# Clustering and table order changed, and spare matmuls on TensorE, in a two-layer transformer kernel on one core

## What was changed

1. Clustering: the lanes 2 and 3 of a tile are multiplied first and have an event of their own, and the member sums lag by four tiles instead of two, with four buffers for the step function.
2. Clustering table: the three parts are written once instead of twice; two small matmuls a block turn them to partitions 0 to 47 and 64 to 111, and the copies into `wt` (112 rows, zeroed once a sequence) need no mask.
3. Cluster tables: the table of quad `g - 1` is worked out after the 32 best of quad `g` are found, while ScalarE computes quad `g`'s exponentials.
4. `keep_busy` issues 128x512 bf16 matmuls whose result nothing reads: 9 in each normalisation, 5 after each output product.

```diff
-ROWS = PARTS * CPAD
+PART_ROWS = PARTS * PATTERNS
+ROWS = 64 + PART_ROWS
+STEP_BUFFERS = 4
...
+                for second, event in ((1, s["second_ready"]), (0, s["first_ready"])):
+                    for g in range(QUADS):
+                        for p in range(2):
...
+                            for lane in range(2 * second, 2 * second + 2):
+                                last = nc.tensor.matmul(out, ohp[...], wt[...], start=(lane % 2 == 0), stop=(lane % 2 == 1))
+                    last.then_inc(event, 1)
...
-                        last = nc.tensor.transpose(flat(turned_at(half)[:, b]), flat(parts[:, half * 8 + b]), m["identb"][:])
+                        for hh in range(2):
+                            last = nc.tensor.matmul(flat(turned_at(half, hh)[:, b]), flat(parts[:, half * 8 + b]),
+                                                    m["identb"][:].rearrange("p (i q c) -> p q i c", i=2, q=2)[:, hh], start=True, stop=True)
...
+                for st in range(TILES):
+                    assign(it, st)
+                    if st >= STEP_BUFFERS:
+                        update(it, st - STEP_BUFFERS)
+                for st in range(TILES - STEP_BUFFERS, TILES):
+                    update(it, st)
...
-                step(nc.vector.tensor_copy(mid[:, 0], whole.unsqueeze(2).broadcast_to(twice)))
-                step(nc.vector.tensor_tensor(rest, whole, mid[:, 0, :, 0], ALU.subtract))
-                step(nc.vector.tensor_copy(mid[:, 1], rest.unsqueeze(2).broadcast_to(twice)))
-                step(nc.vector.tensor_tensor(mid[:, 2], rest.unsqueeze(2).broadcast_to(twice), mid[:, 1], ALU.subtract), s["parts_ready"])
+                step(nc.vector.tensor_copy(parts[:, :, 0], lane_sum))
+                step(nc.vector.tensor_tensor(rest, lane_sum, parts[:, :, 0], ALU.subtract))
+                step(nc.vector.tensor_copy(parts[:, :, 1], rest))
+                step(nc.vector.tensor_tensor(parts[:, :, 2], rest, parts[:, :, 1], ALU.subtract), s["parts_ready"])
...
-                    last = nc.vector.tensor_scalar(wt[:, 8:16, hh::2, :], turned_at(1)[:, :, hh::2, 0:CLUSTERS], m["own"][:, hh:hh + 1], None, ALU.mult)
+                    last = nc.vector.tensor_copy(wt[64 * hh:64 * hh + PART_ROWS, 8:16, hh::2, :], turned_at(1, hh)[:, :, :, 0:CLUSTERS])
...
-                if g >= 1:
-                    act.wait_ge(s["base_read"], g)
...
                 step(nc.vector.tensor_scalar(bias[:, g, :], src, ...), s["bias_ready"])
+                if g >= 1:
+                    table(g - 1)
                 dve.wait_ge(s["exp_ready"], g + 1)
                 dve.sem_inc(s["scores_read"], 1)
                 step(nc.vector.scalar_tensor_tensor(out=m["kept"][:], ...), s["kept_ready"])
-                ... the nine steps of the table, here for quad g
+            table(QUADS - 1)
...
+def keep_busy(nc, m, ps, n):
+    for _ in range(n):
+        nc.tensor.matmul(ps[:, 3584:4096], m["identb"][:], m["q_parts"][:, 0, 0:512], start=True, stop=True)
...
+            keep_busy(nc, m, ps, 5)          # finish_heads, after the output product
...
             for c in range(2):               # layer_norm
+                if c == 0:
+                    keep_busy(nc, m, ps, 2)
                 pe.wait_ge(s["sq_ready"], c + 1)
...
             last.then_inc(s["var_ready"], 1)
+            keep_busy(nc, m, ps, 2)
             pe.wait_ge(s["rstd_ready"], 1)
...
                 last.then_inc(s["rstd_spread"], 1)
+            keep_busy(nc, m, ps, 5)
```

More of the change, by code:

```diff
@@ L102, in load_constants @@
 def load_constants(nc, m, dram):
-    plain = ["ident", "m16", "m4", "own", "thr", "outside", "restart",
+    plain = ["ident", "m16", "m4", "thr", "outside", "restart",
              "number", "same_expert", "earlier_chunk",
@@ L255, in kmeans @@
     x01, ohp, steps, oh, xsT = m["x01"], m["ohp"], m["steps"], m["oh"], m["xsT"]
-    both, wt, parts = m["both"], m["wt"], m["parts"]
+    both, wt = m["both"], m["wt"]
+    parts = flat(m["y"][:])[:, 512:896].bitcast(BF16).rearrange("p (b m a) -> p b m a", b=QUADS * LANES, m=PARTS)
     dist, second = (m[n][:, 0:2 * SC].rearrange("p (b c) -> p b c", b=2) for n in ("t1", "t2"))
@@ L268, in kmeans, with turned_at @@
     firsts = ps[:, 2048:2048 + QUADS * BITS]
-    def turned_at(half):
-        return ps[0:ROWS, 2560 + half * 512:3072 + half * 512].bitcast(BF16).rearrange("p (b i c) -> p b i c", b=8, i=QUADS)
-    with phase(nc, "km", "first_set first_turned pairs_ready second_copied dist_ready prefix_ready steps_ready oh_ready updated "
+    def turned_at(half, hh):
+        return ps[64 * hh:64 * hh + PART_ROWS, 2560 + half * 512:3072 + half * 512].rearrange("p (b i c) -> p b i c", b=8, i=2)
+    with phase(nc, "km", "first_set first_turned first_ready second_ready wt_zeroed second_copied dist_ready prefix_ready steps_ready oh_ready updated "
                          "cent_step tab_step spare_ready parts_ready turned wt_act wt_dve queries_out keys_out zeroed") as (block, s):
@@ L287, in assign @@
                     pe.wait_ge(s["wt_dve"], it + 1)
+                    if isinstance(it, int) and it == 0:
+                        pe.wait_ge(s["wt_zeroed"], 1)
                 if not (isinstance(it, int) and it == 0 and st < 2):
                     pe.wait_ge(s["dist_ready"], it * TILES + st - 1)
[L290 to L297, removed]
+                for second, event in ((1, s["second_ready"]), (0, s["first_ready"])):
+                    for g in range(QUADS):
+                        for p in range(2):
+                            cols = slice((QUADS * g + 2 * p) * CLUSTERS, (QUADS * g + 2 * p + 2) * CLUSTERS)
+                            out = (second_pair(st) if second else first_pair(st))[:, cols]
+                            for lane in range(2 * second, 2 * second + 2):
+                                last = nc.tensor.matmul(out, ohp[:, (2 * g + p) * LANES + lane, st * P:(st + 1) * P], wt[:, g * LANES + lane, 2 * p:2 * p + 2, :],
+                                                        start=(lane % 2 == 0), stop=(lane % 2 == 1))
+                    last.then_inc(event, 1)
             def update(it, st):
@@ L320, in _, with iteration @@
             turn(1)
[L321 to L326, removed]
+            def iteration(it):
+                for st in range(TILES):
[4 more added lines that the diff above has]
+                    update(it, st)
+            iteration(0)
             with nc.tensor.Fori(0, KM_ITERS - 1) as it:
                 turn(it + 2)
[L329 to L334, removed]
+                iteration(it + 1)
             turn(KM_ITERS + 1)
@@ L345, in distance @@
                 dve.wait_ge(s["second_copied"], n + 1)
+                dve.wait_ge(s["first_ready"], n + 1)
                 nc.vector.tensor_tensor(dist[:, st % 2], first_pair(st), second[:, st % 2], ALU.add).then_inc(s["dist_ready"], 1)
@@ L350, in step_function @@
                 dve.wait_ge(s["prefix_ready"], n + 1)
-                if not (isinstance(it, int) and it == 0 and st < 2):
-                    dve.wait_ge(s["oh_ready"], n - 1)
-                nc.vector.tensor_tensor(steps[:, st % 2, :, 1:CLUSTERS + 1], pm[:, st % 2], pm[:, st % 2, :, CLUSTERS - 1:CLUSTERS].broadcast_to([P, HEADS, CLUSTERS]),
+                if not (isinstance(it, int) and it == 0 and st < STEP_BUFFERS):
+                    dve.wait_ge(s["oh_ready"], n + 1 - STEP_BUFFERS)
+                nc.vector.tensor_tensor(steps[:, st % STEP_BUFFERS, :, 1:CLUSTERS + 1], pm[:, st % 2], pm[:, st % 2, :, CLUSTERS - 1:CLUSTERS].broadcast_to([P, HEADS, CLUSTERS]),
                                         ALU.is_equal).then_inc(s["steps_ready"], 1)
@@ L401, in table @@
                                              two[:, 1].rearrange("p g l a -> p (g l) a").unsqueeze(2).broadcast_to([P, QUADS * LANES, 4, 4]), ALU.add))
-                whole, mid = lane_sum, parts[:].rearrange("p b m a c -> p m b a c")
-                twice = [P, QUADS * LANES, 2, PATTERNS]
-                step(nc.vector.tensor_copy(mid[:, 0], whole.unsqueeze(2).broadcast_to(twice)))
-                step(nc.vector.tensor_tensor(rest, whole, mid[:, 0, :, 0], ALU.subtract))
-                step(nc.vector.tensor_copy(mid[:, 1], rest.unsqueeze(2).broadcast_to(twice)))
-                step(nc.vector.tensor_tensor(mid[:, 2], rest.unsqueeze(2).broadcast_to(twice), mid[:, 1], ALU.subtract), s["parts_ready"])
+                step(nc.vector.tensor_copy(parts[:, :, 0], lane_sum))
+                step(nc.vector.tensor_tensor(rest, lane_sum, parts[:, :, 0], ALU.subtract))
+                step(nc.vector.tensor_copy(parts[:, :, 1], rest))
+                step(nc.vector.tensor_tensor(parts[:, :, 2], rest, parts[:, :, 1], ALU.subtract), s["parts_ready"])
             def place(nth):
+                if isinstance(nth, int) and nth == 1:
+                    dve.wait_ge(s["wt_zeroed"], 1)
                 dve.wait_ge(s["turned"], 2 * nth)
                 for hh in range(2):
```

(41 more changed lines are left out.)

## The computation

```python
hsh = (q @ R > 0)                       # 16 bits per token and head
labels = kmeans_l1(hsh, 25, 10)         # 10 updates, then a last assignment
# step: dist = sum|x - cent|; lab = argmin(dist); new = mean of the members
centroids = mean of q over each cluster
cs = softmax(centroids @ k.T * scale)   # 25 x 1024 for each head
top_vals, top_idx = top_k(cs, 32)
mass = top_vals.sum(-1)
new_vals = softmax(q . k[top_idx] * scale) * mass
improved = cs[labels] with new_vals written at top_idx
out = (improved @ v) @ W_o

x = layernorm(x + clustered_attention(x))
x = layernorm(x + experts(x))           # 8 experts, gelu
x = layernorm(x + attention_block(x))   # norm, attention, add, norm, relu ffn, add
x = layernorm(x + channel_mix(x))
```

## Baseline

| What | Value |
|---|---|
| median of 3 runs | 4966.93 us (4963.4 to 4967.73) |
| the profiled execution's own time | 4965.16 us |
| its span | 4963.1 us |
| busy: PE, PEld, DVE, ACT, POOL | 68%, 34%, 61%, 32%, 10% |
| mean granted TensorE clock | 0.725 of full |
| clustering, last wait of VectorE in a tile: L346 idle before it, 352 times | 228.3 us, 226.7 of it for ACT L444 |
| clustering, L444 ACT copy of one bank, each | 0.50 us |
| clustering table: L404 and L406 casts, L407 subtraction, each | 0.43, 0.43 and 0.69 us (L405, on half the elements: 0.43) |
| clustering, L312 turning the table, one iteration | 1.94 us in 16 matmuls |
| normalisations, 24 in all: PE L824, L828, L833 busy | 73.5, 61.8 and 79.5 us |
| normalisation, L833 one phase, slow and fast example | 3.78 and 2.72 us |

### Profiler output for the unedited kernel

The page is one execution under the profiler, slowest core; times in us unless marked ns, Lnnn a source line. Parts: engine busy times, 40 slices in busy tenths (PEclk is TensorE's granted clock), DMA queues, the critical chain, the costliest instruction groups (busy, mean ns, idle before and its releaser), DMA issues. The chain is left out here.

```text
span 4963.1 us, 74392 instructions
## 1 busy us (share of the span) xinstructions
PE 3368.3 (68%) x29632; PEld 1696.6 (34%) x29636; DVE 3049.4 (61%) x4545; ACT 1596.2 (32%) x2860; POOL 491.4 (10%) x356
## 2 busy tenths in 40 slices
PE   4455696445597545498544488178877978887797
PEld 2443223444223444223444223142342234224223
DVE  6766674776684766684766675437525823752582
ACT  2111273111173211164211155015521731452273
POOL 0331000332000233000233000000000000000000
PEclk7555697555597555598655589588986988898798
DMA  1000100000100000010000010101001000100100
GB/s 42 0 0 13 30 27 31 1 0 11 32 27 5 26 0 0 30 37 8 26 0 0 17 39 14 34 11 45 10 5 45 20 4 7 48 10 5 45 20 5
DMA packets 68832, 90.92 MB, mean 18 GB/s; under 512 B 16592, under 2 KB 50000, under 8 KB 68112
## 3 DMA queue, kind: packets, MB, share of 16 engines
q1 hardware_dynamic: 68624, 88.07, 5.5%
HBM read 52.08 MB, written 35.65 MB: 18 GB/s over the span
## 5 line engine op out<-in xcount | busy, mean ns | idle before, releaser
L737 DVE TENSOR_REDUCE neg<-ps 128x1 bf16<-128x1024 f32 x1024 | 1210.4, 1219 | 297.6 <-PE ps L673 297.6
L456 POOL TENSOR_TENSOR oh<-steps 128x400 bf16<-128x400 bf16 x352 | 491.2, 1395 | 2252.9 <-DVE steps L353 2252.9
L723 ACT ACTIVATE probs_again<-ps 128x512 f32<-128x512 f32 x1024 | 530.5, 603 | 435.9 <-PE ps L685 435.4
L723 ACT ACTIVATE probs<-ps 128x512 f32<-128x512 f32 x1024 | 530.2, 603 | 358.1 <-PE ps L685 357.6
L295 PE MATMUL ps<-wt,ohp 96*128 96x50 bf16 x11264 | 519.4, 218 | 52.9 <-DVE wt L412 42.3
L295 PEld LDWEIGHTS ps<-wt,ohp 96*128 96x128 bf16 x11264 | 484.8, 119 | 70.6 <-issue 46.0
L673 PE MATMUL ps<-ka,qa_again 72*128 72x512 bf16 x1024 | 345.9, 423 | 112.0 <-DMA ka<-k_rows 99.9
L673 PE MATMUL ps<-ka,qa 97*128 97x512 bf16 x1024 | 344.5, 422 | 66.8 <-DMA ka<-bias_rows 54.7
L444 ACT ACTIVATE t<-ps 128x400 f32<-128x400 f32 x352 | 177.2, 503 | 651.9 <-PE ps L295 651.9
L362 DVE TENSOR_TENSOR_SCAN yT<-restart,t 128x400 f32<-128x400 f32 x352 | 345.6, 982 | 1.5
L346 DVE TENSOR_TENSOR t<-ps,t 128x400 f32<-128x400 f32 x352 | 199.2, 566 | 228.3 <-ACT t L444 226.7
(11 more groups left out here) (283 smaller groups left out, 3627.5 us busy)
## 6 DMA issues: line engine op xcount, KB each, us to landing
k_rows<-k_parts SPq DMA_DIRECT2D x24, 768.0 KB, 5.5
ka<-k_rows SPq DMA_DIRECT2D x96, 192.0 KB
qa<-q_rows SPq DMA_DIRECT2D x96, 96.0 KB
qa_again<-q_rows SPq DMA_DIRECT2D x96, 96.0 KB
q_rows<-q_parts SPq DMA_DIRECT2D x8, 768.0 KB, 3.3
oht_rows<-oht SPq DMA_DIRECT2D x4, 1024.0 KB, 3.8
bias_rows<-bias SPq DMA_DIRECT2D x16, 256.0 KB, 2.3
qa<-oht_rows SPq DMA_DIRECT2D x32, 100.0 KB
```

Source lines behind the costliest of these rows:

```text
L456: nc.gpsimd.tensor_tensor(oh[:, st, :, 0:CLUSTERS], steps[:, st % 2, :, 1:CLUSTERS + 1], steps[:, st % 2, :, 0:CLUSTERS], ALU.subtract).th ...
L723: nc.scalar.activation(probs[:, step % 2, i, :], chunk_at(n), ACT.Exp, scale=SCALE).then_inc(s["exp_ready"], 1)
L737: nc.vector.tensor_reduce(neg[:, sub % 2, j:j + 1], unit_at(u), AX.X, ALU.max, negate=True).then_inc(s["units_read"], 1)
```

## Forecast, written ahead of the run

The prediction took VectorE, with waits in it, to set the time where the change acts in layer 0. Its terms, 122 + 22 + 23 + 83 + 40 = 290 us, gave 4677 us, with a range of 4615 to 4745 us.

## Timing with the edit

Change in run time: -6.6%.

| What | Before | After |
|---|---|---|
| median of 4 runs | 4967.1 us | 4640.84 us (4635.68 to 4645.03) |
| ratio, 95% interval | | 0.9344 (0.9328 to 0.936) |
| the profiled execution's own time | 4965.16 us | 4645.03 us |
| its span | 4963.1 us | 4643.4 us |
| mean granted TensorE clock | 0.725 | 0.785 |

What follows compares the result with a forecast made beforehand.

Steps and rivals of the forecast that it cites:

- The lag of four tiles: Clustering iterations, layer 0: removes VectorE's 1.04 us wait about three times in each of 40 iterations, 122 us.
- The split of the products: Head of each assignment: lanes 2 and 3 first let ScalarE's copy start earlier, about 0.5 us, 44 times, 22 us.
- The shorter casts and subtraction: Clustering table: 0.43, 0.43 and 0.69 us fall to an estimated 0.3, 0.3 and 0.43, 44 times 0.52, 23 us.
- The turn of the table: Clustering table: turning moves as many columns as before, so nothing was counted for it.
- The tables' order: Cluster tables: VectorE's waits of 6.18 and 0.78 us are covered for three quads of four, 12 times 6.96, 83 us.
- The spare matmuls: Normalisations and the phase following: clock held for half of 24, estimated 1.7 us net for each, 40 us.
- The feared cost in the queue: Normalisations at the low clock: spares queue before the variance sums, delaying each phase several us; part of a 4990 us case.

## Afterwards

### Why the prediction was right

The forecast was 4677 us with a range of 4615 to 4745; measured were 4640.84 us. The sum was 290 us and the gain is 326 by the medians, 320 by the two profiled spans. The main cause of the measured outcome is VectorE's chain in the clustering, 186 of those 320 us, and in it the wait for GpSimd's one-hot above all, 121 us; the tables give 81 and the spare matmuls about 53. The mechanisms were as forecast but for one term put at nothing and one priced too low.

- **The lag of four tiles, 122 us.** Right. TensorE had held back a tile's products until GpSimd's one-hot of two tiles earlier was done, and VectorE waited 1.04 us for it three times an iteration. The lag by itself in the kernel before shortened an iteration from 32.40 to 29.35 us and the clustering by 120.6 us; the whole kernel took 4837.61 us, 129 less.
- **The split of the products, 22 us.** Right beside the lag: 0.46 us in the mean at the head of each of 44 assignments, 20 us. But the two are not independent. With the lag put back to two tiles in the changed kernel it took 4700.13 us: only 59 us are lost, not 122, since the split shortens the same loop by 0.5 us: the wait is 0.57 us there instead of 1.04. The forecast added the terms in the one order in which that is right: the lag first, at full price, the split only at the heads.
- **The shorter casts and subtraction, 23 us.** Right: the table part of an iteration fell from 6.39 to 5.87 us, 0.52 us 44 times.
- **The turn of the table, put at nothing because it moves as many columns.** This step missed. The columns are as many (32 matmuls of 64 for 16 of 128), but they took 1.05 us for 1.94 at the same granted clock of 0.50. In the records of the trace before, a matmul of 128 columns starts 107 ns after the last one. After, the two matmuls of 64 columns that write partitions 0 to 47 and 64 to 111 start within 7 ns of each other, and the next two 53 ns later: each pair ran side by side. The Trainium skill, "TensorEngine Tiling (Array Packing)", section "Key Properties", says that tiles of the array can load weights and multiply in parallel; this trace agrees. VectorE's two copies gave part of it back, 1.16 us for 0.77. The net is 0.49 us, 22 us in all; with the old form of the table put back the clustering grew by 45.3 us, casts and turn together, and the kernel by 34, to 4675.1. The Trainium skill, "VectorE: DVE Perf Modes", section "Why PSUM operands drop a tier", has an fp32 operand in PSUM read at the plain rate and a bf16 one up to twice as fast; here one copy of 400 columns took 0.57 us from fp32 and 0.43 from bf16, which fits in direction, though the two copies also differ in operation and in partitions.
- **The tables' order, 83 us.** Right, 81. The waits of 6.18 and 0.78 us are covered by the next quad's search for three quads of four; with the old order put back the kernel took 4721.34 us, 80.5 more.
- **The spare matmuls, 40 us.** Right in kind, too small in size: without them the changed kernel took 4705.58 us, 65 more by the medians and 53 by the spans. The forecast let the spares hold the clock in half of the 24 normalisations, yet took 1.7 us net 24 times; for half of them it would have been 20 us. In fact 14 of the 24 ran wholly at the full clock, where none did before. A normalisation of layer 0 fell from 12.4 us at a granted clock of 0.50 to 8.2 at 1.00, and attention of layer 1 behind them by 3 us a sequence. The feared cost in the queue is real where the clock stays low, but small: one normalisation at 0.55 took 13.9 us, and without spares the same code took 12.5 at 0.50, so all nine cost 1.4 us. (The kernel before had 11.3 us there, since its first products began at the upper clock and took 2.55 us for 3.75.) The five at the end of a normalisation and of the output product matter most: without them, but with the four inside, the kernel took 4684.86 us, 44 more.

So of the 30 us by which the gain in the two spans exceeds the forecast, the turn gives 22 and the spares 13; the other terms came out 5 us smaller than forecast. The medians add 6. That the result still lies well inside the range owes something to its width, since both misses went the same way.

What stays open is why the same normalisation gets the one clock or the other. Inside one run the same code took 8.3 and 13.9 us. The changed kernel with the old table had its normalisations 13.7 us shorter in its trace, though their code is the same; whether other code around them did it or the one execution, no run here separates. The Trainium skill, "TensorE: Matmul & The Clock Gate", section "What's actually happening", says that how many matmuls run slow before the clock rises differs between runs of one kernel; with one trace of each kernel, no run here shows that. A difference under some 15 us between two kernels of this kind can be the clock, and was read from the stage, not from the total.

### What to carry to other kernels

Where a wait stands regularly in a loop, write out the loop that makes it (here step function, one-hot, member sums, products, copy, sum) before you price cures: two cures of the same loop don't add up, and the second is worth only what the first leaves. A stage of the same kernel that lacks the suspected wait (here the last assignment, at 1.98 us a tile) gives its price in advance. Spare matmuls pay where TensorE's short products lie between barriers, but they have to reach across the gap at the end of a phase; inside a phase alone they gave 21 of 65 us, and where the clock stayed low they cost 0.8 us. For a small gain compare the stage it is in, since the granted clock elsewhere moved by as much.

### What the runs showed of the hardware that was not expected

- Matmuls into two separate halves of the output partitions overlap: 32 of 128x64 with 48 rows of output took 1.05 us at a granted clock of 0.50. They start in pairs within 7 ns, and the pairs lie 53 ns apart, half of the 107 ns between two matmuls of 128 columns in the kernel before.
- VectorE's two copies behind one another took 0.77 us together when each covered 96 partitions from the same start (0.43 us each), and 1.16 us when the first started at partition 0 and the second at 64 (0.57 each): the first two start 0.35 us apart and overlap, the second two 0.58 us apart and do not. They also differ in operation, type and number of partitions, and no run separates these.
- The clock rises inside the clustering, where it stood at 0.50 throughout before: 0.61 in the mean after, 0.50 with the lag alone, 0.53 in the changed kernel with the old table. After 128 products in a row (4.91 us from 367.57 on), 32 products took 0.97 us at a granted clock of 1.00 from 373.14 on, and 1.52 us at 0.50 two us later. It won next to nothing there, since VectorE sets the pace: 1.98 us a tile with the lag alone at 0.50 too.
